# Head-mixing scores in 128 + 64 rows, the 64-row products of two tiles side by side, with four score banks

**Profiler page.** The page is one execution under the profiler, slowest core; times in us unless marked ns, Lnnn a source line. Parts: engine busy times, 40 slices in busy tenths (PEclk is TensorE's granted clock), DMA queues, the critical chain, the costliest instruction groups (busy, mean ns, idle before and its releaser), DMA issues.

```text
span 1039.3 us, 20978 instructions
## 1 busy us (share of the span) xinstructions
PE 904.8 (87%) x7284; PEld 738.8 (71%) x7285; DVE 539.8 (52%) x1715; ACT 419.2 (40%) x1132; POOL 259.4 (25%) x388
## 2 busy tenths in 40 slices
PE   7688889879999999998799999737999907985996
PEld 3458759657888888887576666637999905784996
DVE  0496496474444646444455666674433374375333
ACT  0262553413553544543246666303555401411552
POOL 1100100242322323320323333104444211012431
PEclk9899899889999999999899999957999956976997
DMA  9700000020000000000000000192111091042112
GB/s 356 246 1 1 1 0 1 1 92 1 2 2 2 2 3 2 2 2 3 1 0 2 2 2 1 26 270 83 44 44 43 31 217 34 1 156 85 44 39 84
DMA packets 27996, 50.07 MB, mean 48 GB/s; under 512 B 4476, under 2 KB 21740, under 8 KB 27020
## 3 DMA queue, kind: packets, MB, share of 16 engines
q1 hardware_dynamic: 23756, 40.55, 13.3%
q0 software_dynamic: 4160, 8.46, 2.5%
HBM read 41.13 MB, written 7.86 MB: 47 GB/s over the span
## 4 chain that ended last, share of the span: by engine, by line
PE 78%; DVE 16%; issue 2%; DMA 2%; ACT 1%; POOL 0%; SPq 0%; ACTq 0%; DVEq 0%; POOLq 0%
PE bank L585 11%; PE bank L822 8%; PE bank L594 7%; PE bank L667 6%; PE bank L785 6%; PE bank L553 5%; PE bank L603 4%; PE bank L677 3%; PE bank L795 3%; PE bank L410 3%; PE bank L560 2%; PE bank L693 2%; DVE st L1113 2%; PE bank L470 2%; PE bank L444 2%
## 5 line engine op out<-in xcount | busy, mean ns | idle before, releaser
L585 PE MATMUL bank<-low,qg 96*120 96x288 f32 x464 | 133.4, 410 | 0.5 <-DVE low L1234 0.5
L1669 POOL TENSOR_TENSOR rstd<-ve,mhalf 96x3 f32<-96x3 f32 (+1 forms) x44 | 35.6, 810 | 325.6 <-DVE ve L1119 325.6
L1274 DVE TENSOR_REDUCE nm<-bank 120x1 f32<-120x288 f32 x116 | 53.1, 457 | 109.7 <-PE bank L585 108.2
L1705 POOL TENSOR_TENSOR qg<-low,wlT 96x240 f32<-96x240 f32 x116 | 68.9, 596 | 161.1 <-PE bank L585 143.6
L978 ACT ACTIVATE pt<-bank,nm 120x288 f32<-120x288 f32 x116 | 58.1, 501 | 108.3 <-DVE nm L1274 107.9
L594 PEld LDWEIGHTS bank<-wms,pt 121*96 121x96 f32 x696 | 84.9, 162 | 16.6 <-issue 0.6
L594 PE MATMUL bank<-wms,pt 121*96 121x120 f32 x696 | 90.1, 265 | 0.4 <-ACT big L989 0.4
L585 PEld LDWEIGHTS bank<-low,qg 96*120 96x120 f32 x464 | 76.7, 183 | 18.0 <-issue 2.1
L822 PE MATMUL bank<-low,big 128*128 x504 | 87.5, 329 | 0.7 <-ACT big L1064 0.7
L822 PEld LDWEIGHTS bank<-low,big 128*128 128x128 f32 x504 | 81.6, 189 | 3.8 <-issue 3.8
L667 PE MATMUL bank<-low,qg 96*126 96x288 f32 x224 | 75.8, 421 | 0.9 <-DVE low L1234 0.9
(11 more groups left out here) (234 smaller groups left out, 1682.0 us busy)
## 6 DMA issues: line engine op xcount, KB each, us to landing
low<-in_ew SPq DMA_DIRECT2D x16, 579.0 KB, 7.3
big<-in_patches SPq DMA_DIRECT2D x7, 1024.0 KB, 12.9
big<-in_ew SPq DMA_DIRECT2D x4, 1152.0 KB, 13.9
big<-in_ew SPq DMA_DIRECT2D x4, 768.0 KB, 19.4
tokens<-y SPq DMA_DIRECT2D x3, 864.0 KB, 17.5
z<-results SPq DMA_DIRECT2D x8, 216.0 KB, 3.9
low<-in_qkv_w SPq DMA_DIRECT2D x2, 768.0 KB, 10.6
big<-in_ew SPq DMA_DIRECT2D x4, 384.0 KB, 12.4
```

The source lines that it names most:

```text
L585: mm = pe.matmul(bank[v % 3][0:MR, 0:N], qg[v % 4][0:r, k, :], kT[0:r, k, N * b:N * b + N], start=(k == 0), stop=(k == CK - 1))
L1274: dve.tensor_reduce(nm[v % 4][0:MR, :], bank[v % 3][0:MR, 0:N], AX.X, ALU.max, negate=True)\
L1705: pool.tensor_tensor(qg[u][0:CP, :, :].rearrange("p k (h n) -> p k h n", h=H), qT[0:CP, :, n0:n0 + RT].unsqueeze(2).to_broadcast([CP, CK, ...
```

**Starting point.**

- Median of 3 runs: 1046.11 us (1042.27 to 1048.22)
- The profiled execution's own time: 1041.38 us
- Its span in the trace: 1039.3 us
- PE busy: 904.8 us (87%)
- DVE, ACT, POOL busy: 539.8, 419.2, 259.4 us (52%, 40%, 25%)
- Line 585 (scores): first and last product start: 247.3 and 477.9 us
- Granted clock, 260 to 480 us: 1.00 of full
- Share of the chain that ended last: PE 78%, DVE 16%

**Task.**

```python
h = _L0_tok_ref(x, ...)                                  # patch transformer, 4 batches of 256 tokens
h = jnp.concatenate([h, txt], axis=1)                    # 4 batches of 288 tokens, 192 channels
h = h + _L0_attn_ref(_layernorm(h, axis=-1), ...)        # the stage that is changed
h = h + _L0_ffn_ref(_layernorm(h, axis=-1), ...)         # attention and an 8-expert mixture
h = h + _L1_attn_ref(_layernorm(h, axis=-1), ...)
h = h + _L1_ffn_ref(_layernorm(h, axis=-1), ...)

# _L0_attn_ref: 12 heads of 16, W_l and W_w mix heads before and after the softmax
attn = jnp.einsum('bhnd,bhmd->bhnm', q, k)               # q scaled by 16 ** -0.5
attn = jnp.einsum('bhnm,hg->bgnm', attn, W_l) + b_l[None, :, None, None]
attn = jax.nn.softmax(attn, axis=-1)
attn = jnp.einsum('bhnm,hg->bgnm', attn, W_w) + b_w[None, :, None, None]
reaction = 3.0 * jnp.einsum('bhnk,bhkm->bhnm', attn - eye, attn) + attn
attn = attn + lamb[None, :, None, None] * reaction
out = jnp.einsum('bhnm,bhmd->bhnd', attn, v)
```

**Patch.** The 192 channels are split as 128 + 64 rows rather than 96 + 96. `first_qkv` writes queries and keys in this layout, with the last 64 channels twice: on rows 0 to 63 and on rows 64 to 127. Scores of two tiles are issued together: two 128-row products, then two 64-row products, one tile on the upper and one on the lower rows. Scores rotate over four banks. The first and the second outputs share bank 6. The bias leaves the product (a constant along the keys cancels in the softmax); behind each row maximum an extra VectorE instruction on a 120 x 1 operand waits for the maximum to be written (`link`), subtracts `bl` from it and adds `bl` again.

```diff
-        wlT = sb("wlT", [CP, CK, H])
+        wlT = sb("wlT", [128, CK, H])
+        bl = sb("bl", [MR, 1])
...
+            def first_qkv():
+
+                w = wqkv96[0]
+                for b in range(B):
+                    pe.wait_ge(act_evac, free_at[("yT", 5, b, CK - 1)])
+                    for j, reader in ((0, "act"), (1, "dve")):
+                        ps = claim(("qk", 5, b, j, 0), reader)
+                        for k in range(CK):
+                            mm = pe.matmul(ps[:, 0:N], w[:, k, C * j:C * j + 128], yT96[:, k, N * b:N * b + N],
+                                           start=(k == 0), stop=(k == CK - 1))
+                        done(mm, reader)
+                        ps = claim(("qk", 5, b, j, 1), reader)
+                        for k in range(CK):
+                            for r in (0, 64):
+                                mm = pe.matmul(ps[r:r + 64, 0:N], w[:, k, C * j + 128:C * j + C],
+                                               yT96[:, k, N * b:N * b + N], start=(k == 0), stop=(k == CK - 1))
+                        done(mm, reader)
...
-            def scores(v):
-                b = v // JT
-                pe.wait_ge(tk_q, v + 1)
-                if v >= 3:
+            def scores_of_two(v):
+
+                pe.wait_ge(tk_q, v + 2)
+                if v >= 4:
                     pe.wait_ge(tk_exp, v - 2)
-                for k in range(CK):
-                    r = CP + k
-                    mm = pe.matmul(bank[v % 3][0:MR, 0:N], qg[v % 4][0:r, k, :], kT[0:r, k, N * b:N * b + N],
-                                   start=(k == 0), stop=(k == CK - 1))
-                mm.then_inc(tk_s, 1)
+                for u in (v, v + 1):
+                    b = u // JT
+                    pe.matmul(bank[u % 4][0:MR, 0:N], qg[u % 4][:, 0, :], kT[:, 0, N * b:N * b + N],
+                              start=True, stop=False, skip_group_check=True)
+                for u in (v, v + 1):
+                    b, r = u // JT, 64 * (u % 2)
+                    pe.matmul(bank[u % 4][0:MR, 0:N], qg[u % 4][r:r + 64, 1, :], kT[r:r + 64, 1, N * b:N * b + N],
+                              start=False, stop=True, skip_group_check=True).then_inc(tk_s, 1)
 
             def mix(v):
                 pe.wait_ge(tk_w, v + 1)
                 if v >= 2:
                     pe.wait_ge(tk_at, v - 1)
                 for c in range(NT):
-                    mm = pe.matmul(bank[3 + v % 2][0:CP, MR * c:MR * c + MR], pt[v % 4][:, CP * c:CP * c + CP],
+                    mm = pe.matmul(bank[4 + v % 2][0:CP, MR * c:MR * c + MR], pt[v % 4][:, CP * c:CP * c + CP],
...
             def first_outputs(b, q):
                 k = NT * b + q
                 pe.wait_ge(tk_at, JT * b + min(10 * q + 10, JT))
-                if k:
+                if b and q < 2:
+                    pe.wait_ge(tw_o, k - 1)
+                elif q:
                     pe.wait_ge(tu_kept, k)
-                over_keys(bank[5], lambda c, h: vpad[0:CP, NT * b + c, h, :], b, q).then_inc(tu_mm, 1)
+                over_keys(bank[6], lambda c, h: vpad[0:CP, NT * b + c, h, :], b, q).then_inc(tu_mm, 1)
...
             def second_outputs(b, q):
                 k = NT * b + q
                 pe.wait_ge(tz_kept, NT * b + NT)
-                if k:
+                if q == 0:
+                    pe.wait_ge(tu_kept, k + NT)
+                elif q == 1 or b == B - 1:
                     pe.wait_ge(tw_o, k)
+                else:
+                    pe.wait_ge(tu_kept, NT * b + NT + 1)
                 over_keys(bank[6], lambda c, h: znat[:, c, h, :], b, q).then_inc(tw_mm, 1)
...
-                if v < NV:
-                    scores(v)
+                if v < NV and v % 2 == 0:
+                    scores_of_two(v)
...
-            queries(5, HD ** -0.5)
+            for b in range(B):
+                for o in range(CK):
+                    ps = take(("qk", 5, b, 0, o))
+                    act.activation(qT[:, o, N * b:N * b + N], ps[:, 0:N], ACT.Copy, scale=HD ** -0.5)\
+                        .then_inc(act_evac, 1)
...
-                dve.tensor_reduce(nm[v % 4][0:MR, :], bank[v % 3][0:MR, 0:N], AX.X, ALU.max, negate=True)\
-                    .then_inc(tk_max, 1)
+                link(dve.tensor_reduce(nm[v % 4][0:MR, :], bank[v % 4][0:MR, 0:N], AX.X, ALU.max, negate=True))
+                dve.tensor_scalar(nm[v % 4][0:MR, :], nm[v % 4][0:MR, :], bl[:, 0:1], bl[:, 0:1],
+                                  ALU.subtract, ALU.add).then_inc(tk_max, 1)
...
-                    qg[u][0:CP, :, :].rearrange("p k (h n) -> p k h n", h=H),
-                    qT[0:CP, :, n0:n0 + RT].unsqueeze(2).to_broadcast([CP, CK, H, RT]),
-                    wlT[:, :, :].unsqueeze(3).to_broadcast([CP, CK, H, RT]), ALU.mult).then_inc(tk_q, 1)
+                    qg[u][:, :, :].rearrange("p k (h n) -> p k h n", h=H),
+                    qT[:, :, n0:n0 + RT].unsqueeze(2).to_broadcast([128, CK, H, RT]),
+                    wlT[:, :, :].unsqueeze(3).to_broadcast([128, CK, H, RT]), ALU.mult).then_inc(tk_q, 1)
...
```

More of the change, by code:

```diff
@@ L198, in build @@
         lam_b = sb("lam_b", [128, HG])
-        qg = [sb(f"qg{i}", [CP + 1, CK, MR]) for i in range(4)]
+        qg = [sb(f"qg{i}", [128, CK, MR]) for i in range(4)]
         qb = [q.rearrange("p k m -> p (k m)")[0:CP, :] for q in qg]
@@ L569, in free_banks @@
                         holder[i] = None
+            def first_qkv():
[14 more added lines that the diff above has]
+                        done(mm, reader)
+                    for i in range(NT):
+                        t = NT * b + i
+                        ps = claim(("v", 5, t), "dve")
+                        for k in range(CK):
+                            mm = pe.matmul(ps[0:CP, 0:C], yT96[:, k, CP * t:CP * t + CP],
+                                           w[:, k, 2 * C:3 * C], start=(k == 0), stop=(k == CK - 1))
+                        done(mm, "dve")
             pe.wait_ge(fused_consts, 1)
@@ L574, in _ @@
             pe.wait_ge(ld_fused, LD_FUSED)
-            qkv96(5, wqkv96[0])
+            first_qkv()
             free_banks()
-            def scores(v):
-                b = v // JT
-                pe.wait_ge(tk_q, v + 1)
-                if v >= 3:
+            def scores_of_two(v):
+                pe.wait_ge(tk_q, v + 2)
+                if v >= 4:
                     pe.wait_ge(tk_exp, v - 2)
-                for k in range(CK):
-                    r = CP + k
-                    mm = pe.matmul(bank[v % 3][0:MR, 0:N], qg[v % 4][0:r, k, :], kT[0:r, k, N * b:N * b + N],
-                                   start=(k == 0), stop=(k == CK - 1))
-                mm.then_inc(tk_s, 1)
+                for u in (v, v + 1):
[6 more added lines that the diff above has]
+                              start=False, stop=True, skip_group_check=True).then_inc(tk_s, 1)
             def mix(v):
@@ L977, in softmax @@
                     act.wait_ge(tk_mix, v - 3)
-                act.activation(pt[v % 4][0:MR, :], bank[v % 3][0:MR, 0:N], ACT.Exp, bias=nm[v % 4][0:MR, :],
+                act.activation(pt[v % 4][0:MR, :], bank[v % 4][0:MR, 0:N], ACT.Exp, bias=nm[v % 4][0:MR, :],
                                accum_out=sums[v % 4][0:MR, :]).then_inc(tk_exp, 1)
@@ L988, in keep @@
                     act.wait_ge(tw_mm, NT * b + q - 3)
-                act.activation(AT[(NT * b + q) % 4][:, :, :, n0:n0 + RT - known], bank[3 + v % 2][0:CP, 0:NT * MR]
+                act.activation(AT[(NT * b + q) % 4][:, :, :, n0:n0 + RT - known], bank[4 + v % 2][0:CP, 0:NT * MR]
                                .rearrange("p (c h n) -> p c h n", c=NT, h=H)[:, :, :, known:RT],
@@ L998, in keep_first @@
                     act.wait_ge(tw_o, k - 2)
-                act.activation(uT[:, :, r0:r0 + n], bank[5][:, 0:HG * RN].rearrange("p (g n) -> p g n", g=HG)[:, :, 0:n],
+                act.activation(uT[:, :, r0:r0 + n], bank[6][:, 0:HG * RN].rearrange("p (g n) -> p g n", g=HG)[:, :, 0:n],
                                ACT.Copy).then_inc(tu_kept, 1)
@@ L1230, in keys_values @@
                         ps = take(("qk", n, b, 1, o))
-                        dve.tensor_copy(kT[0:CP, o, N * b:N * b + N], ps[0:CP, 0:N]).then_inc(dve_evac, 1)
+                        r = 128 if n == 5 else CP
+                        dve.tensor_copy(kT[0:r, o, N * b:N * b + N], ps[0:r, 0:N]).then_inc(dve_evac, 1)
                     for t in three(b):
@@ L1681, in _ @@
             pool.wait_ge(pool_step, 2)
-            pool.memset(kT[CP:CP + 1, 1, :], 1.0).then_inc(pool_step, 1)
-            pool.wait_ge(pool_step, 3)
             pool.memset(ones[:, :], 1.0)
@@ L1818, in _ @@
                 sp.dma_start(wqkv96[i][:, :, :], a["qkv96"][i]).then_inc(ld_fused, 16)
-            sp.dma_start(wlT[:, :, :], a["wlT"]).then_inc(ld_fused, 16)
+            for r, k, lo, hi in ((0, 0, 0, 96), (96, 0, 96, 128), (0, 1, 128, 192), (64, 1, 128, 192)):
```

(6 more changed lines are left out.)

**Predicted.** TensorE was taken to bound the stage: 28 us saved on 58 pairs, less 5 us for waits and 1 us for doubled columns, leaves 22 us, so 1046 - 22 = 1024 us, range 1013 to 1040.

**Outcome.** The edit cost 0.77% of the run time.

The changed kernel takes 1050.34 us in the median of 11 runs (1047.53 to 1052.54), the kernel before in the same comparison 1043.99 us: a ratio of 1.0077, 95% interval 1.0052 to 1.0102. The medians are 6.4 us apart, the ratio stands for 8 us; 22 us less were forecast. Executions of one kernel differ in their mean granted clock: of 25 executions of the kernel before that were timed beside four of the experiments, 19 at 0.910 to 0.915 took 1037.95 to 1044.76 us, and 6 at 0.906 to 0.908 took 1046.39 to 1049.60 us.

The account below looks back on a forecast made before the run.

Parts of the forecast that it names:

- the 2.7 forecast: Attention scores: a pair of tiles was to shrink from 3.18 to about 2.7 us.
- TensorE bounds the stage: Attention stage: TensorE's products follow each other without a gap, 1.59 us a tile, 0.98 us of it four score records.
- 64-row products on different rows run two at a time: Scores: 64-row products on different rows overlap in twos, read from line 795's 24 records in 1.54 us.
- So the four cost 0.49 us and a pair loses 0.49 us: Scores of two tiles: 1.47 us instead of 1.96; 58 pairs, 28 us in all.
- The rate came from the expert mixture's 24 64-row records in a row (line 795): Source of the overlap claim: 0.064 us a record at line 795 against 0.127 at line 785.
- The forecast's alternative of 0.73 us for the four: Pair's 64-row score products: overlap may be incomplete, the first record lacking a partner; 14 us of gain remain.
- 5 us for TensorE's waits: Attention pairs: deduction for TensorE's waits, shared output bank included, as the mixing three tiles behind has only a small margin.
- 1 us for the doubled columns of keys and queries: Making of queries and keys: 1 us deducted from the gain for their doubled columns.
- The forecast's rival: Attention pairs: VectorE over 1.6 us a tile, small steps set the pace, 3.4 us a pair, 1059 us; slower: 0.06.

**Why the prediction was wrong.**

The forecast was 22 us faster; the change made the kernel 0.8% slower, 6 to 8 us. The main cause is that the gain of running 64-row products side by side was mostly paid back at the two changes of height around each group of them: 3.05 us a pair of tiles instead of the 2.7 forecast, against 3.18 before. What was left of it (0.13 us on 58 pairs, 7.5 us) went into waits, and a slower start of the stage then made the kernel slower. The step of the forecast that failed is the price of a pair's four 64-row products, which had no term for the changes of height; the terms for waits and for the doubled columns were too small as well.

- *TensorE bounds the stage.* Right as far as the pair goes. With one full-height product in place of the two side-by-side ones (the odd tile's second product left out) and the small VectorE instruction left out as well, a pair took 2.69 us and the kernel 1025.6 us, 0.9834 of the kernel before. The margin is small, though: the stretch from the first score to the last first outputs got 21.6 us shorter (234.62 to 213.04), not the 28 us of 58 pairs.
- *64-row products on different rows run two at a time.* Right. With these products issued twice per pair, the four additional records cost 0.50 us, one full-height record being 0.24.
- *So the four cost 0.49 us and a pair loses 0.49 us.* This is the step that failed, in size. The four cost 0.67 us (309.53 to 310.20), the full-height products ahead of them take 1.07 us (308.46 to 309.53) instead of 0.97 (304.36 to 305.33 in the kernel with full-height products only), and the twelve mixings behind take 1.31 (307.15 to 308.46) instead of 1.23. Together that is 0.36 us a pair, 21 us on 58 pairs. At each change the weight load of the next products, which otherwise starts while the products ahead still run, starts only together with its own first product. The Trainium skill has this rule in "TensorEngine Tiling (Array Packing)", Key Properties: changing the tiling mode, not just the tile, drains TensorE. By that rule the trace agrees, with 0.18 us a change here. Taken away alone, by one full-height product in place of the two 64-row ones and the small instruction kept, the changes were worth 14.1 us in the stretch and the kernel took 1037.4 us (0.9959): a shorter pair uncovers waits.
- *The rate came from the expert mixture's 24 64-row records in a row (line 795), 0.064 us each, and its six full-height ones (line 785), 0.127 us each.* Both are averages over a group, and the changes of height hide in both, so that the ratio came out as two. The records one by one, in the trace of the kernel before:

```profile
728.42 0.28 PE L785 MATMUL bank<-big,low 128*128 128x128 f32 x1
728.62 0.38 PE L795 MATMUL bank<-big,low 64*128 64x128 f32 x2
...
728.84 0.39 PE L795 MATMUL bank<-big,low 64*128 64x128 f32 x4
...
729.95 0.28 PE L795 MATMUL bank<-big,low 64*128 64x128 f32 x2
...
730.37 0.39 PE L785 MATMUL bank<-big,low 128*128 128x128 f32 x2
```

  The full-height records start 0.11 us apart (727.86 to 728.42 in five steps), and so do the pairs of 64-row ones (728.84 to 729.95 in ten). Four steps are longer: the last full-height record to the first pair 0.20 us, the first pair to the second 0.22, the last pair to the next full-height record 0.21 (729.95 to 730.16), and that record to its next 0.21. Together they are some 0.39 us over four plain steps. So the price of entry and exit stood in the trace before, close to the 0.36 us that the change then paid; spread over 24 records it looked small. The forecast's alternative of 0.73 us for the four came close to the 0.67 measured, but for another reason (a first record without a partner), and without what the neighbours lose.
- *5 us for TensorE's waits.* Too small. The stretch from the first score to the last first outputs was 0.3 us longer than before although the pairs saved 7.5 us, so 7.8 us went elsewhere. The waits of TensorE that the profile lists there come to some 6 us, against 0.9 before; the rest is in pauses too short for that list, and was not located. Leaving out the small VectorE instruction alone gave back 4.2 us. Kept full-height and serial, with pairs as long as before, the same stretch was 3.0 us longer than before; how these 3 us split between the pairs, the shared output bank and the first pair's fill was not tried. With the forecast's own pair of 2.69 us and the small instruction kept, the stretch was 13.7 us shorter than before instead of 28, so 14.7 us went to waits, and 6.8 us without the instruction. So with the pair right and the other terms as they were, the 1024 us forecast would still have been missed (1037.4 us).
- *1 us for the doubled columns of keys and queries.* Wrong: from the first turn of the tokens to the first score the kernel lost 7.6 us. One 128-column product instead of two 64-column ones side by side gave 5.9 us of them back (36.72 to 30.85), and the kernel took 1043.7 us, 1.0006 of the kernel before. The side-by-side products cost 0.67 us a batch more at full clock (6.50 against 5.83), 2.7 us for four. The rest is the clock: the stage begins after an idle stretch of TensorE (6.84 us) at a granted clock of 0.5 (1.2 GHz), and stays there for some 17 us with the side-by-side products, 10 with the full-width ones, 6.5 before the change, PE being busy all the while. The six kernels that keep the side-by-side columns, and otherwise differ in the scores or the maximum, have this stretch within 0.02 us of each other (36.70 to 36.72). That these products delay the clock's return is shown, in one profiled execution of each kernel; why they do is not.
- *Not foreseen:* in the profiled execution 2.7 us more at the end of the stage, where a stretch of 6.8 us at half the clock fell on busy products. It was there again with one full-height product in place of the two 64-row ones. It was absent without the small VectorE instruction, with the full-width columns, with both second products full-height, and with the 64-row products issued twice. So it does not go with one part of the change. The kernels end their products at different times, which may decide it; that was not tried, and it was seen in one execution of each kernel only.
- The forecast's rival, VectorE holding 1.6 us a tile and setting the pace, was not what happened: its four instructions for a tile take 1.23 us together (0.45, 0.27, 0.15 and 0.36), and leaving the small one out left the pair at 3.05 us.

**What to carry to other kernels.**

Products that use a part of the rows or columns side by side need a price for each entry and exit of the mode, not only for the columns: at 0.36 us a group here, a group that saves 0.49 us is nearly worthless. With twice as many of them in a group the price was paid once, so longer groups are the way to a gain. Before taking a rate from another stage, look at the single records at both ends of the group there, and not at the average. Once the main engine's work shrinks, price the waits anew: here they grew from some 8 to 15 us when the pair went from 3.05 to 2.69 us. And cost the preparation (here the doubled layout) at the clock that its stretch really has: with most of the slower start taken away the kernel was level with the one before (1.0006).

**What the runs showed of the hardware.**

- Changes between full-height and 64-row products in float32: 0.36 us for the two of a group, with the weight load of the next height starting only together with its first product (0.39 us idle from load to load, 22.7 us in all ahead of the 64-row products). In the expert mixture, with 128 moving columns in place of 288, it was some 0.39 us.
- After an idle stretch, busy half-width products side by side ran at a granted clock of 0.5 for about 10 us longer than the products before the change (16.8 against 6.5 us).
- The margin of the small steps matters more the faster TensorE is: a 0.27 us VectorE instruction with its wait cost 4.2 us with pairs of 3.05 us and 7.8 us with pairs of 2.69 us.
